# Low parts of B and C: a repeated product minus the high part in PSUM, copied by ScalarE, in place of VectorE's subtraction

## The chip, the cores and the metric

One core of a Trainium2 chip (trn2). The metric is the device time of one execution in microseconds (us); lower is better. TensorE, VectorE, ScalarE, GpSimd and SyncE each run their own list of instructions in order and meet through semaphores.

## What is computed

The reference is a network of two layers over x of shape 8 x 512 x 128, each `x + s * silu(g)` after a layer norm. In layer 0, `s` is a gated linear mix with an exponential decay over the sequence, and `g` a shared network plus 2 of 8 experts. In layer 1, `g` is again 2 of 8 experts, and `s` is a selective state-space scan, which is what the change touches:

```python
xp = jnp.einsum('blhd,ed->blhe', xh, Wx)
B_x = xp[..., DT_RANK:DT_RANK + D_STATE]
C_x = xp[..., DT_RANK + D_STATE:]
...
A_bar = jnp.exp(dt_t[..., None] * A[None, :, None, :])
h = A_bar * h + (dt_t * x_t)[..., None] * B_t[:, :, None, :]
y_t = jnp.einsum('bhdn,bhn->bhd', h, C_t)
```

There are 16 states, 16 heads of 8 channels, and the scan runs along the 512 tokens. B and C are small projections of the normalised x.

## The kernel before

One function, `plan()`, writes out the whole order of work by hand as a list of stages (`PLAN`), and each engine walks that same list and issues its own part of each stage. So within an engine the order is fixed, and a wait in one stage holds everything behind it on that engine.

Layer 1 runs batch by batch (8 batches b, 16 states n, step t = 16 b + n, so 128 steps). A step has on TensorE `spread_b(t+1)`, half a unit of expert work (`up`, lines 544 to 560, and `down`, lines 562 to 572; sometimes `turn`, a transpose of expert rows) and `spread_c(t)`; on VectorE `scan`, `m` (state times C) and `bx` (u times B), plus the copies of expert results (`take`, line 1121); on ScalarE the exponentials `abar` (line 794, for batches 0 to 2 one per step with a table load at line 788 each, later four or eight together), the experts' activations (line 718) and copies of the turned rows (lines 700 and 702); on GpSimd the sum over states, and gathers and scatters of expert rows.

B and C of a batch are made compact in four sets (`set b s`, s = 0 and 1 for B, 2 and 3 for C; each serves 8 states), each an fp32 product `wset[s] x x1T` of 128x512 into the one PSUM bank GM. A spread then copies a state's rows out to all channels by a product with the 0/1 matrix `pick`. As that product runs on fp32r operands, which carry fewer bits, each set is kept as a high part `bch` (ScalarE's rounded copy, `set_high`, line 785) and a low part `bcl` (`set_low`, line 1170), and each spread adds the two products (lines 591 and 592).

GM is shared: each of its users on TensorE waits until `gm_taken` says that the user before has been copied out (`bank_m`). Also `x1T`, `dt`, `logits1`, `rank`, `open` and `project` use it. `set_high` does not free GM, only `set_low` does.

In the plan a set and its low part stand about one step apart:

```python
put(b, 0, [[("set", b, 1)], [("lo", b, 1), ("set", b, 3)], [("lo", b, 3)]])
put(b, 2, [[("project", b - 1)]])
put(b, n, [[("dt", b + 1)], [("soft", b + 1), ("set", b + 1, 0)], [("lo", b + 1, 0), ("set", b + 1, 2)],
           [("lo", b + 1, 2), ("dtu", b + 1)]])
```

Batch 0 has sets 0 and 2 and their low parts ahead of the first step. So behind `lo b 0` stands `set b 2`, behind `lo b 1` stands `set b 3`, and behind `lo b 3` (from batch 1 on) `project b-1`: three of four low parts are followed at once by a GM user. Behind `lo b 2` stands `spread_b`. `soft` (lines 774 to 778) is a table load and three passes of ScalarE; `dtu` (lines 1160 to 1166) is four passes of VectorE.

Of the kernel before, what the change touches and what calls it, by code (L numbers as in the profile page):

```python
P, B, S, J, C, E, K = 128, 8, 512, 4, 4, 8, 2
# [203 lines left out]
GM_SETS = {s[1:]: i for i, s in enumerate(s for s in PLAN if s[0] == "set")}  # L205
# [10 lines left out]
def run(nc, ctx, dram):  # L216
# [6 lines left out]
    def sb(name, shape, dt=F32):  # L223
        return ctx.enter_context(nc.sbuf_tensor(name, shape, dt))
# [4 lines left out]
    def sem(name):  # L229
        return ctx.enter_context(nc.semaphore(name))  # L230
# [5 lines left out]
    PY, GX, GM = psum("PY"), psum("GX"), psum("GM")  # L236
# [15 lines left out]
    sw = sb("sw", [P, WROW])  # L252
    mask_h, wset, wt = sb("mask_h", [P, P]), sb("wset", [P, 4, P]), sb("wt", [P, P])
    pick = sb("pick", [P, HALF, P], F32R)
    wo, bout = sb("wo", [P, P]), sb("bout", [1, S])
    half16, zero, zseen = sb("half16", [P, 2 * JJ]), sb("zero", [P, BT * P]), sb("zseen", [P, E])

# [78 lines left out]
    x1_out = [sem(f"x1_out{i}") for i in range(2)]  # L336
    f_out = [sem(f"f_out{i}") for i in range(2)]
    ln_made, dt_made, u_made, abar_made = sem("ln_made"), sem("dt_made"), sem("u_made"), sem("abar_made")
    set_hi = sem("set_hi")
    b_done, c_done, bx_made, scan_made, m_made, y_sum = (  # L340
        sem("b_done"), sem("c_done"), sem("bx_made"), sem("scan_made"), sem("m_made"), sem("y_sum"))
    dve_own, act_own = sem("dve_own"), sem("act_own")
# [129 lines left out]
    def _(pe):  # L472
# [113 lines left out]
        def compact(b, s):  # L586
            bank_m("set", b, s)
            pe.matmul(GM[:, :], wset[:, s, :], x1T[b % 4][:, :], start=True, stop=True).then_inc(gm_done, 1)  # L588

        def spread(n, s, bank, done):  # L590
            pe.matmul(bank[:, :], pick[:, n % HALF, :], bch[:, s, :], start=True, stop=False)  # L591
            pe.matmul(bank[:, :], pick[:, n % HALF, :], bcl[:, s, :], start=False, stop=True).then_inc(done, 1)  # L592
# [30 lines left out]
        for stage, *a in PLAN:  # L623
            if stage == "xT":
                transpose_x(*a)
            elif stage == "nT":
                transpose_n(*a)
            elif stage == "turn":
                turn(*a)
            elif stage == "logits":  # L630
                logits(*a)
            elif stage == "rank":
                ranks(*a)
            elif stage == "r_in":
                attend("r_in", a[0], rin, wa[:, 2, :])
            elif stage == "v_in":
                attend("v_in", a[0], vin, wa[:, 3, :])
            elif stage == "open":
                counts(*a)
            elif stage == "up":  # L640
                if a == [0, 0]:
                    pe.wait_ge(wvo_made, 1)
                if a == [2 * GB, 0]:
                    pe.wait_ge(cst1_in, CST1)
                    pe.matmul(PB[0][:, 0:P], wx64[:, 0, :], wx64[:, 1, :], start=True, stop=True).then_inc(wt_done, 1)
                up(*a)
            elif stage == "down":
                down(*a)
            elif stage == "x1T":
                transpose_x1(*a)  # L650
            elif stage == "logits1":
                logits1(*a)
            elif stage == "dt":
                step_sizes(*a)
            elif stage == "set":
                compact(*a)
            elif stage == "spread_b":
                spread_b(*a)
            elif stage == "spread_c":
                spread_c(*a)  # L660
            elif stage == "project":
                project(*a)

    @block.scalar
    def _(act):
# [114 lines left out]
        def set_high(b, s):  # L780
# [3 lines left out]
                act.wait_ge(done, (b - 1) * NS + HALF * (s % 2 + 1))  # L784
            act.activation(bch[:, s, :], GM[:, :], ACT.Identity).then_inc(set_hi, 1)

        def decays(first, end):
            act.preload_act_table_set("natural_log_exp_and_others")  # L788
            for t in range(first, end):
                b, n = divmod(t, NS)  # L790
                act.wait_ge(dt_made, b + 1)
                if t >= AST:
                    act.wait_ge(scan_made, t - AST + 1)
                act.activation(abar[:, t % AST, :], dt[b % 2][:, :], ACT.Exp, scale=aneg[:, n:n + 1]).then_inc(abar_made, 1)  # L794
# [36 lines left out]
        for stage, *a in PLAN:  # L831
            if stage == "norm":
                scale_rows(*a)
            elif stage == "xT":
                take_xT(*a)
            elif stage == "nT":
                take_nT(*a)
            elif stage == "turn":
                take_rows(*a)
            elif stage == "logits":  # L840
                router_exp(*a)
            elif stage == "up":
                if a == [2 * GB, 0]:
                    act.wait_ge(cst1_in, CST1)
                    act.activation(aneg[:, :], cols1[:, CA:CA + NS], ACT.Exp).then_inc(a_made, 1)
                    act.activation(pick[:, :, :], picks[:, :, :], ACT.Identity).then_inc(pick_made, 1)
                hidden(*a)
            elif stage == "r_in":
                tanh_r(*a)
            elif stage == "weigh_a":  # L850
                weigh_first(0, *a)
            elif stage == "weigh_a2":
                weigh_first(1, *a)
            elif stage == "tanh":
                tanh_z(0, *a)
            elif stage == "tanh2":
                tanh_z(1, *a)
            elif stage == "xn1":
                normalise1(*a)
            elif stage == "x1T":  # L860
                take_x1T(*a)
            elif stage == "dt":
                step_parts(*a)
            elif stage == "soft":
                soft(*a)
            elif stage == "set":
                set_high(*a)
            elif stage == "abar":
                if a[0] == 0:
                    act.wait_ge(wset_made, 1)  # L870
                decays(*a)
            elif stage == "gate":
                gate(*a)
            elif stage == "project":
                take_s1(*a)
            elif stage == "zn":
                normalise2(*a)
# [80 lines left out]
    def _(dve):  # L958
# [206 lines left out]
            dve.wait_ge(dt_made, b + 1)  # L1165
            dve.tensor_tensor(u[b % 2][:, :], dt[b % 2][:, :], x1T[b % 4][:, :], ALU.mult).then_inc(u_made, 1)

        def set_low(b, s):
            dve.wait_ge(set_hi, GM_SETS[b, s] + 1)
            dve.tensor_tensor(bcl[:, s, :], GM[:, :], bch[:, s, :].bitcast(F32), ALU.subtract).then_inc(gm_taken, 1)  # L1170

        def state_in(t):
            b = t // NS
            dve.wait_ge(b_done, t + 1)
# [53 lines left out]
        for stage, *a in PLAN:  # L1228
            if stage == "stats":
                statistics(*a)  # L1230
            elif stage == "norm":
                normalise(*a)
            elif stage == "route":
                route(*a)
            elif stage == "route1":
                route1(*a)
            elif stage == "weight1":
                weight1(*a)
            elif stage == "place":
                place(*a)  # L1240
            elif stage == "open":
                table(*a)
            elif stage == "yslot":
                place_out(*a)
            elif stage == "mix":
                mix(*a)
            elif stage == "v_in":
                gated(*a)
            elif stage == "take":
                if a == [2 * GB]:  # L1250
                    dve.wait_ge(a_made, 1)
                    dve.wait_ge(wt_done, 1)
                    dve.tensor_scalar(aneg[:, :], aneg[:, :], -1.0, None, ALU.mult)
                    dve.tensor_tensor(wt[:, :], PB[0][:, 0:P], mask_h[:, :], ALU.mult)
                    dve.tensor_tensor(wset[:, :, :], wset[:, :, :], mask_h[:, None, :].to_broadcast([P, 4, P]),
                                      ALU.mult).then_inc(wset_made, 1)
                take(*a)
            elif stage == "weigh_b":
                experts(*a)
            elif stage == "weigh_b2":  # L1260
                experts2(*a)
            elif stage == "x1":
                first_out(*a)
            elif stage == "nmr1":
                shift1(*a)
            elif stage == "nmr2":
                shift2(*a)
            elif stage == "dtu":
                step_out(*a)
            elif stage == "lo":  # L1270
                set_low(*a)
            elif stage == "bx":
                state_in(*a)
            elif stage == "scan":
                state_scan(*a)
            elif stage == "m":
                state_out(*a)
            elif stage == "scale2":
                scale2(*a)
            elif stage == "out":  # L1280
                last_out(*a)
# [83 lines left out]
```

## Time and profile before

| | |
|---|---|
| median of 3 runs | 1039.61 us (1037.2 to 1045.07) |
| the profiled execution | 1036.71 us, of which the span is 1034.9 us |
| mean granted clock of TensorE | 0.872 of full |

The first 300 us are layer 0 for the most part, 300 to 900 us are the 128 steps of the scan with expert work between, and the last 135 us are the tail of gathers and outputs. Busy times are unions of intervals whose matmul ends are modelled, so a TensorE that is busy 80% is closer to full than it looks. In the chain of work that ended last, each piece lasts from the end of the piece before it, so a row there gives what an instruction adds in a stream, while the timeline shows its start and its modelled end.

### The profile page before, as it was taken

Reading aid. Unit: us, or ns where it says so; the run is one execution under the profiler, and the core shown is the slowest. Engines: PE = TensorE matmul, PEld = TensorE weight load, DVE = VectorE, ACT = ScalarE, POOL = GpSimd, SP = SyncE. Lnnn points to the kernel's source line nnn. Section 1 sums busy time; section 2 is a strip of 40 time slices with the busy share of each in tenths; the row PEclk is TensorE's granted clock in tenths of the full one; section 3 lists DMA queues with packets and bytes.
Section 4 is the critical chain, followed back from the end, with each engine's and each line's share of the span. In section 5 each row is a group of like instructions: output and inputs, shape, how many; then the busy total and the mean of one; then the engine's idle time right before and its main releaser. Section 6 shows DMA issues by size and latency. Waiting matters only on the chain.

```text
span 1034.9 us, 13953 instructions
## 1 busy us (share of the span) xinstructions
PE 716.7 (69%) x3956; PEld 602.6 (58%) x3956; DVE 617.4 (60%) x1403; ACT 537.0 (52%) x1037; POOL 438.6 (42%) x405
## 2 busy tenths in 40 slices
PE   1758588888347785989888688688688787885000
PEld 1647477777236674778666566677567666674000
DVE  3544243313133878779877688878695687883323
ACT  2322434433236778889787367555555666741112
POOL 2234215032433355357224655366544445534452
PEclk9888899899767999999999789889999898998555
DMA  8101435463222143335434254333343354442021
GB/s 266 58 26 51 143 128 189 124 191 118 76 84 72 39 130 96 112 115 159 121 118 131 90 145 136 95 106 117 121 132 128 119 149 136 152 128 87 25 69 33
DMA packets 81474, 116.83 MB, mean 113 GB/s; under 512 B 10868, under 2 KB 65397, under 8 KB 81398
## 3 DMA queue, kind: packets, MB, share of 16 engines
q1 hardware_dynamic: 72194, 98.89, 30.7%
q0 software_dynamic: 8192, 16.79, 5.1%
q8 instruction: 32, 0.52, 0.2%
q10 hardware_dynamic: 1012, 0.25, 0.1%
q14 instruction: 44, 0.36, 0.1%
HBM read 83.39 MB, written 32.51 MB: 112 GB/s over the span
## 4 chain that ended last, share of the span: by engine, by line
PE 38%; DVE 23%; issue 13%; ACT 12%; POOL 7%; DMA 3%; SPq 2%; DVEq 0%; ACTq 0%; POOLq 0%
PE PY L569 13%; PE PH L559 9%; POOL xin L924 5%; ACT abar L794 3%; PE GX L485 3%; DVE hb L1183 2%; DVE hb L1193 2%; PE GM L588 2%; PE PC L591 2%; PE PC L592 2%; DVE PB L1176 2%; DVE st L968 2%; DVE z L1128 1%; POOL rows_in L909 1%; PE PB L591 1%
## 5 line engine op out<-in xcount | busy, mean ns | idle before, releaser
L569 PE MATMUL PY<-wst,hid 128*128 128x128 f32 x1472 | 212.9, 291 | 81.8 <-DVE yb L1121 62.1
L569 PEld LDWEIGHTS PY<-wst,hid 128*128 128x128 f32 x1472 | 204.4, 205 | 108.0 <-issue 67.5
L935 POOL TENSOR_TENSOR y<-y,hb 128x512 f32<-128x512 f32 x120 | 153.3, 1277 | 230.8 <-DVE hb L1193 229.6
L718 ACT ACTIVATE hid<-PH,wst 128x256 f32<-128x256 f32 x368 | 153.2, 469 | 121.6 <-PE PH L559 121.3
L559 PE MATMUL PH<-xgT,wst 128*128 128x256 f32 x736 | 202.7, 400 | 8.3 <-ACT xgT L702 6.6
L909 POOL DMA_INDIRECT rows_in<-xr,slot x128 | 130.0, 1016 | 172.8 <-DVE slot L1058 103.3
L924 POOL DMA_INDIRECT xin<-rows_out,yslot x128 | 125.9, 984 | 115.6 <-issue 69.1
L559 PEld LDWEIGHTS PH<-xgT,wst 128*128 128x128 f32 x736 | 143.5, 202 | 33.4 <-issue 7.1
L1183 DVE TENSOR_TENSOR_SCAN hb<-abar,PB 128x512 f32<-128x512 f32 x128 | 155.7, 1217 | 2.5 <-DVE seen L1017 0.4
L1193 DVE TENSOR_TENSOR hb<-hb,PC 128x512 f32<-128x512 f32 x120 | 80.7, 672 | 46.2 <-PE PC L592 44.6
L1121 DVE TENSOR_TENSOR yb<-PY,wst 128x256 f32<-128x256 f32 x92 | 38.6, 419 | 71.7 <-PE PY L569 64.5
L591 PE MATMUL PC<-bch,pick 128*128 128x512 f32 x128 | 65.2, 510 | 20.7 <-DVE hb L1193 20.7
L788 ACT ACT_TABLE_LOAD x56 | 71.8, 1283 | 1.0
L591 PE MATMUL PB<-bch,pick 128*128 128x512 f32 x128 | 71.0, 555 | 0.0
L1176 DVE TENSOR_TENSOR PB<-rin,PB 128x512 f32<-128x512 f32 x64 | 44.1, 689 | 24.7 <-PE PB L592 24.6
L569 PE MATMUL PY<-sw,hid 128*128 128x128 f32 x256 | 39.6, 305 | 26.7 <-DVE sy L1121 26.7
L569 PEld LDWEIGHTS PY<-sw,hid 128*128 128x128 f32 x256 | 38.8, 221 | 32.0 <-issue 25.6
L1128 DVE SCALAR_TENSOR_TENSOR z<-xin,wgt 128x128 f32<-128x128 f32 x64 | 21.0, 389 | 56.1 <-ACT xin L732 56.0
L592 PE MATMUL PC<-bcl,pick 128*128 128x512 f32 x128 | 53.1, 415 | 0.0
L592 PE MATMUL PB<-bcl,pick 128*128 128x512 f32 x128 | 52.7, 411 | 0.0
L1176 DVE TENSOR_TENSOR PB<-tr,PB 128x512 f32<-128x512 f32 x64 | 44.1, 690 | 13.3 <-PE PB L592 13.0
L700 ACT ACTIVATE xgT<-GX,cols 128x256 f32<-128x256 f32 x46 | 21.8, 473 | 53.4 <-PE GX L485 53.3
(182 smaller groups left out, 1080.3 us busy)
## 6 DMA issues: line engine op xcount, KB each, us to landing
wst<-in_ew SPq DMA_DIRECT2D x92, 578.0 KB, 4.1
xg<-rows_in SPq DMA_DIRECT2D x92, 128.0 KB, 2.1
rows_out<-yb SPq DMA_DIRECT2D x92, 128.0 KB
rows_in<-zero SPq DMA_DIRECT2D x60, 128.0 KB, 1.9
xin<-in_x SPq DMA_DIRECT2D x8, 256.0 KB, 4.3
rows_in<-xr,slot POOLq DMA_INDIRECT x128
xres<-in_x SPq DMA_DIRECT2D x8, 256.0 KB, 4.6
xin<-rows_out,yslot POOLq DMA_INDIRECT x128
```

Of the source, the lines that this page charges most:

```text
L559: last = pe.matmul(PH[h][:, i * BLOCK:(i + 1) * BLOCK], w_first(w, 2 * h + i), x, start=True, stop=True)
L569: last = pe.matmul(PY[:, j * P:(j + 1) * P], hid[m % 2][c][:, j * P:(j + 1) * P], w_second(w, c), start=c == 0, stop=c == C - 1)
L591: pe.matmul(bank[:, :], pick[:, n % HALF, :], bch[:, s, :], start=True, stop=False)
L592: pe.matmul(bank[:, :], pick[:, n % HALF, :], bcl[:, s, :], start=False, stop=True).then_inc(done, 1)
L718: last = act.activation(hid[m % 2][c][:, :], PH[h][:, i * BLOCK:(i + 1) * BLOCK], ACT.Relu if layer0(m) or m not in ORD else ACT.Gelu, bia ...
L788: act.preload_act_table_set("natural_log_exp_and_others")
L909: pool.indirect_dma_start(xg_row[:, :], bass.IndirectOffsetOnAxis(ap=slot[layer][:, p, at:at + 1], axis=0), rows_of[:, c, :], None).then_i ...
L924: pool.indirect_dma_start(yt[r % 2][:, k, c, :], None, yg_row[o][:, :], bass.IndirectOffsetOnAxis(ap=yslot[layer][:, p, at:at + 1], axis=0 ...
L935: pool.tensor_tensor(y[b % 2][:, :], y[b % 2][:, :], hb[t % HST][:, :], ALU.add).then_inc(y_sum, 1)
L1176: dve.tensor_tensor(PB[t % 2][:, :], u[b % 2][:, :], PB[t % 2][:, :], ALU.mult).then_inc(bx_made, 1)
L1183: dve.tensor_tensor_scan(hb[t % HST][:, :], abar[:, t % AST, :], PB[t % 2][:, :], 0.0, ALU.mult, ALU.add).then_inc(scan_made, 1)
L1193: dve.tensor_tensor(out[:, :], hb[t % HST][:, :], PC[:, :], ALU.mult).then_inc(m_made, 1)
```

## The change

In place of VectorE's subtraction, TensorE does the set's fp32 product once more into GM, adds to it in PSUM the product of a negative identity matrix `nident` (fp32r) with `bch`, and ScalarE copies the sum out as `bcl`, which frees GM. The `lo` stages stay where they are in the plan, but are now TensorE's and ScalarE's. ScalarE makes `nident` once.

```diff
+    nident = sb("nident", [P, P], F32R)
...
-    set_hi = sem("set_hi")
+    set_hi, set_lo, nident_made = sem("set_hi"), sem("set_lo"), sem("nident_made")
...
+        def remainder(b, s):
+            if (b, s) == (0, 0):
+                pe.wait_ge(nident_made, 1)
+            pe.wait_ge(set_hi, GM_SETS[b, s] + 1)
+            pe.matmul(GM[:, :], wset[:, s, :], x1T[b % 4][:, :], start=True, stop=False)
+            pe.matmul(GM[:, :], nident[:, :], bch[:, s, :], start=False, stop=True).then_inc(set_lo, 1)
...
+            elif stage == "lo":
+                remainder(*a)
...
+        def set_low(b, s):
+            act.wait_ge(set_lo, GM_SETS[b, s] + 1)
+            act.activation(bcl[:, s, :], GM[:, :], ACT.Identity).then_inc(gm_taken, 1)
...
+                    act.activation(nident[:, :], ident[:, :], ACT.Identity, scale=-1.0).then_inc(nident_made, 1)
...
+            elif stage == "lo":
+                set_low(*a)
...
-        def set_low(b, s):
-            dve.wait_ge(set_hi, GM_SETS[b, s] + 1)
-            dve.tensor_tensor(bcl[:, s, :], GM[:, :], bch[:, s, :].bitcast(F32), ALU.subtract).then_inc(gm_taken, 1)
...
-            elif stage == "lo":
-                set_low(*a)
```

## Rows read from the trace of the kernel before

**Rows 1.** The page's busy times; one stretch: PE, PEld, DVE, ACT, POOL busy, clock, DMA
```profile
PE 716.7 (69%) x3956; PEld 602.6 (58%) x3956; DVE 617.4 (60%) x1403; ACT 537.0 (52%) x1037; POOL 438.6 (42%) x405
600.00:750.00 150.00, 119.79 (x635) 97.66 (x633) 121.66 (x264) 89.72 (x172) 83.68 (x76) 0.92 0.38 118
```
**Rows 2.** Groups by line and shape: low part, high part | busy us, mean ns | idle before
```profile
L1170 DVE TENSOR_TENSOR bcl<-GM,bch 128x512 fp32r<-128x512 f32 x32 | 22.0, 687 | 25.7 <-ACT bch L785 25.7
L785 ACT ACTIVATE bch<-GM 128x512 fp32r<-128x512 f32 x32 | 19.0, 594 | 17.8 <-PE GM L588 17.8
```
**Rows 3.** The chain in order of time, 712 to 728 us: start, us, what
```profile
717.83 0.23 PE PC L592
718.06 0.86 PE GM L588 x2
...
719.38 0.86 PE PH L559 x4
720.24 0.89 PE PY L569 x8
...
721.60 1.05 PE GM L613 x2
```
**Rows 4.** Timeline, 309 to 319 us: start, us, what [idle before, its releaser]
```profile
309.62 1.12 PE L588 MATMUL GM<-xn,wset 128*128 128x512 f32 x2 [1.36 <-ACT rl L770]
310.78 0.60 ACT L785 ACTIVATE bch<-GM 128x512 fp32r<-128x512 f32 x1 [1.21 <-PE GM L588]
311.41 0.69 DVE L1170 TENSOR_TENSOR bcl<-GM,bch 128x512 fp32r<-128x512 f32 x1 [7.37 <-ACT bch L785]
312.15 2.08 PE L588 MATMUL GM<-xn,wset 128*128 128x512 f32 x2 [1.41 <-DVE bcl L1170]
```
**Rows 5.** Timeline of ScalarE, 420 to 426 us
```profile
423.69 0.47 ACT L700 ACTIVATE xgT<-GX,cols 128x256 f32<-128x256 f32 x1
```
**Rows 6.** The chain in order of time, 418 to 430 us
```profile
422.89 0.86 PE GM L588 x2
```
**Rows 7.** Timeline, 460 to 478 us, around the low part of set 0 of batch 2
```profile
463.04 1.28 ACT L788 ACT_TABLE_LOAD   x1
...
463.80 1.13 PE L588 MATMUL GM<-xT,wset 128*128 128x512 f32 x2 [2.60 <-DVE bcl L1170]
...
465.68 0.59 ACT L785 ACTIVATE bch<-GM 128x512 fp32r<-128x512 f32 x1
465.70 0.69 DVE L1176 TENSOR_TENSOR PB<-tr,PB 128x512 f32<-128x512 f32 x1
```
**Rows 8.** Timeline, 683 to 692 us, the same of batch 5
```profile
683.91 1.12 PE L588 MATMUL GM<-xn,wset 128*128 128x512 f32 x2 [0.75 <-DVE bcl L1170]
...
685.17 0.60 ACT L785 ACTIVATE bch<-GM 128x512 fp32r<-128x512 f32 x1
...
691.63 0.50 PE L591 MATMUL PC<-bch,pick 128*128 128x512 f32 x1 [1.48 <-DVE hb L1193]
```
**Rows 9.** Timeline, the same of batch 4 (609 to 616 us) and of batch 7
```profile
613.05 0.39 ACT L702 ACTIVATE xgT<-GX 128x256 f32<-128x256 f32 x1
614.83 1.64 PE L588 MATMUL GM<-xn,wset 128*128 128x512 f32 x2 [3.94 <-DVE bcl L1170]
...
839.07 1.13 PE L588 MATMUL GM<-xT,wset 128*128 128x512 f32 x2 [1.03 <-DVE bcl L1170]
842.27 0.60 ACT L785 ACTIVATE bch<-GM 128x512 fp32r<-128x512 f32 x1
```
**Rows 10.** TensorE by stretches after a stall: length, busy us, granted clock, DMA share
```profile
464.00:468.00 4.00, 4.00 (x13) 0.64 0.15 51
...
528.00:532.00 4.00, 4.00 (x22) 1.00 0.10 33
```
**Rows 11.** The chain in order of time, 462 to 476 us
```profile
465.52 1.71 PE PH L559 x4
467.22 1.58 PE PY L569 x8
```

## The prediction

> **What bounds the kernel now.** I read the page first, then the busy times by stretches, then the chain of work that ended last, then the timeline around each of the 32 low parts, and last TensorE's clock after stalls. The page and the stretches say that no engine is full on average: in a stretch of the scan, 600 to 750 us, VectorE is busy 121.7 of 150 us, TensorE 119.8, ScalarE 89.7 [rows 1]. So the shares do not decide; the chain does. It shows two kinds of place. Around the low parts of sets 1 and 3 of a batch TensorE runs back to back and is itself the chain: a spread ends, and the next set's product or `project` follows without a gap [rows 3]. The same pattern stands in the chain at 12 low parts: of set 1 in batches 1, 2, 3, 5, 6 and 7, and of set 3 in batches 1 to 6. Around the low parts of sets 0 and 2 TensorE stands still, because `soft` keeps ScalarE from the high part, and the chain runs over ScalarE or VectorE [rows 7, 8]. The low part itself is cheap today: VectorE's 32 subtractions are busy 22.0 us and waited for the high part for 25.7 us [rows 2], and mostly off the chain.
>
> **What goes, what comes.** VectorE loses 32 subtractions of 687 ns [rows 2]. TensorE gains for each an fp32 product, which adds 0.86 us in a stream, and one fp32r product of 128x512, for which the trace has the second half of a spread, 0.23 us [rows 3]: 1.09 us, in all 35 us. ScalarE gains 32 copies like the high part's, 594 ns each [rows 2], 19 us. What is new above all is the **handoff**: a GM user behind a low part waited for a subtraction that was long done; now TensorE makes the remainder, waits for ScalarE's copy of it, and only then goes on. Worked out: 0.86 + 0.23 for the products; 0.04 to ScalarE's start (its high-part copy starts 310.78, the product ends 309.62 + 1.12 = 310.74); 0.60 copy; 0.05 to TensorE's next start (312.15 after 312.10) [rows 4]; and the next product starts on an empty array, 1.12 instead of 0.86 [rows 3, 4], so 0.26 more. That is 2.04 us, of which TensorE works 1.09 and stands 0.95.
>
> *Sets 1 and 3.* A whole step lies between set and low part here and ScalarE is not behind, so the high part is ready. Is ScalarE free when the remainder ends? At batch 1 the row ahead of the place ends at 423.69 + 0.47 = 424.16 [rows 5]; the remainder, begun where the set's product stands in the stream today, 422.89 [rows 6], would be done at 422.89 + 1.09 + 0.04 = 424.0. ScalarE is free 0.1 to 0.2 later, but the high part that it makes next waits for the handoff too. That is within the error, so I add nothing; if it is later still, see the rivals. A full handoff on the chain at `lo b 1` in six batches and at `lo b 3` in six (batches 1 to 6): 12 x 2.04 = 24.5. In batches 0 and 4 the chain at `lo b 1` held VectorE's own subtraction, which goes: 2 x (2.04 - 0.69) = 2.7. `lo 0 3` has a spread behind it, no GM user: 1.1. `lo 7 3` lies beside a chain that has gone over to ScalarE and VectorE: nothing, at most 2.0. Sum 28.3 us.
>
> *Sets 0 and 2, batches 1 to 7.* The wait for the high part stays, but moves from VectorE to TensorE, which anyway stood there. Behind the high part ScalarE has in its list the next step's table load, exponential and activations, before it comes to the low copy. In batch 2 it is through with those at 465.68; today it then makes the next high part. Now it copies the low part there until about 466.3, and set 2's product starts at 466.3 instead of 463.80: 2.5 us later [rows 7]; likewise in batches 1 and 3. In batch 5 the same gives 685.17 + 0.60 + 0.05 - 683.91 = 1.9 [rows 8], and in 6. In batch 4 VectorE was late with other work; the copy could be made at 613.44 and the product start at 614.1 instead of 614.83: 0.7 gained. In batch 7, 842.27 + 0.65 - 839.07 = 3.85 lost [rows 9]. Then TensorE pays 1.1 more for `lo b 2`. But the stretch behind has slack: in batch 5 TensorE stands 1.48 us for VectorE at 691.63 [rows 8], and the like in batches 1, 3 and 6. VectorE, rid of subtraction and wait, comes to `bx` sooner, yet must wait there for the spread behind set 2's product, which is late by those same 2.5 or 1.9 us: in batch 2 the spread is ready at about 468.0 against `bx` today at 465.70 [rows 7], so `dtu` behind it is 2.3 later less the 0.6 to 0.7 of the subtraction that no longer stands between: 1.7. Taking in each batch the later of the two paths: 2.0, 2.5 and 1.7 for batches 1 to 3; 0.4 for 4 (0.7 gained, 1.1 paid); 1.5 and 1.1 for 5 and 6; 1.0 for 7, where VectorE's output work covers most. Sum 10.2; bounds 4 (VectorE's relief used in full) and 22 (nothing absorbed: 14.3 + 7.7).
>
> *Batch 0, sets 0 and 2,* ahead of the first step with little beside them. Today VectorE subtracts (311.41) while ScalarE goes straight on to `soft` [rows 4]; now one whole handoff stands ahead of `soft` on ScalarE, and most of the second is hidden behind experts: 2.5. `nident` is one small copy, 0.3.
>
> **Sum.** 28.3 + 10.2 + 2.5 + 0.3 = 41.3 us on the profiled execution's 1036.7 gives 1078. Its time lies 2.9 us under the median of the runs, 1039.6, which with 41.3 gives 1081. I say 1080.
>
> Nothing on the queues of SyncE and GpSimd moves in their lists; they wait with the rest. What is costed at nothing is VectorE's 22 us: they are gained only where VectorE sets the pace, and there TensorE's later spread takes it back.
>
> **A rule on the clock.** After the 2.60 us stall of batch 2 the granted clock was 0.64 in the stretch behind it, after the like stall of batch 3 it was 1.00 [rows 10]; TensorE had stood idle both times, and the slow one paid 1.71 for the `up` that takes 0.86 in the stream [rows 3, 11]; the levels between which it moved are 1.2 and 2.4 GHz. The new stalls in batches 1, 3, 5, 6 and 7 are longer in sum, broken by one remainder.
>
> The Trainium skill, "TensorE: Matmul & The Clock Gate", section "HAM oscillation — how this bites in real kernels", warns that idle gaps between matmul bursts send the array back to half rate. By that rule each longer stall could cost a slow stretch; by the row of batch 3 none need. The trace bears it out half.
>
> **Rivals.**
> 1. *ScalarE or the clock makes it worse.* If each of the five other stalls brings one slow stretch like that of batch 2, it costs (1.71 - 0.86) + (1.58 - 0.89) and a little for the spreads, 1.7 each [rows 3, 11], 8.5 in all; if ScalarE is one table load late (1.28 [rows 7]) at the six handoffs of sets 1 and 3 in batches 0 to 2, 7.7. Either gives 1089, both 1097. For it: ScalarE has no margin in batch 1 [rows 5], and one of two like stalls was followed by the low clock [rows 10]. Against it: ScalarE mostly waits for TensorE, and both shift together. 17%.
> 2. *The handoffs are hidden.* If TensorE's stand of 0.95 finds slack nearby each time and only the products count, on about 24 places, 24 x 1.09 = 26, or less where VectorE's relief is used: 1055 to 1066. Against it: the chain runs through TensorE with no gap [rows 3]. 20%.
> 3. *Other side: VectorE sets the pace and the relief pays.* VectorE is the busier engine in 600 to 750 us [rows 1]. If its list is what all wait for, 22.0 us go from it and up to 25.7 of waiting, while 35 us of products fall into TensorE's idle 30 us per 150 [rows 1]. At best all 22 come off the time: 1018. It decides once the added work and handoffs on the chain cost less than the 0.69 that a subtraction gives back, per low part. Of the chain around the low parts the subtraction makes few pieces, which I summed to 6 us, so even full success there is worth 6: 1034. 4%.
> 4. *A wash*, gains and losses within 1%: 5%.
>
> The forecast case itself, 54%, has the range 1067 to 1088. A measurement of this kernel can tell about 1% from no change, that is 10 us. Slower by over 1%: 0.54 + 0.17 + 0.20 = 0.91; within 1%: 0.05; faster: 0.04. For 8 in 10 I take in the upper half of rival 2 and most of rival 1: 1060 to 1096.
>
> **What would show it.** Right: line 1170's group gone, VectorE busy near 595; TensorE busy up by 30 to 40 us; a new group of products of `nident` and `bch` x32; in the view of waits the products of sets 2 and 3 and of `project` waiting for ScalarE's `bcl`, about 0.65 us each at sets 1 and 3; set 2's product 2.5 us after today's place in batches 1 to 3. Wrong: the products behind a low part start without idle time (rival 2); clock under 0.9 in the stretches from 300 to 900, or ScalarE starting the low copy more than 0.1 us after the remainder in sets 1 and 3 (rival 1); a chain that no longer runs through TensorE at sets 1 and 3 (rival 3).

## The result, and the profile after

| | before | after |
|---|---|---|
| median of the runs beside each other | 1040.94 us (4 runs, 1037.2 to 1045.07) | 1073.37 us (4 runs, 1071.9 to 1074.61) |
| ratio, 95% interval | | 1.031, 1.0267 to 1.0353 |
| span of the profiled execution | 1034.9 us | 1071.6 us |
| granted clock of TensorE | 0.872 | 0.877 |

The change makes the kernel 3.1% slower: 32.4 us between the medians, 36.7 us between the two profiled spans. The forecast was 1080 us with a range of 1060 to 1096, so the time lies inside, 7 us under the forecast.

The page of after: busy times, the chain's shares by engine, and the stretch 600 to 750 us.

```profile
PE 760.2 (71%) x4052; PEld 621.2 (58%) x4052; DVE 596.4 (56%) x1371; ACT 556.3 (52%) x1070; POOL 438.4 (41%) x405
...
PE 44%; DVE 17%; ACT 16%; issue 12%; POOL 7%; DMA 2%; SPq 2%; ACTq 0%; DVEq 0%; POOLq 0%
...
600.00:750.00 150.00, 124.66 (x636) 97.87 (x635) 118.42 (x257) 88.34 (x176) 84.01 (x77) 0.93 0.37 113
```

The same share line of the page of before:

```profile
PE 38%; DVE 23%; issue 13%; ACT 12%; POOL 7%; DMA 3%; SPq 2%; DVEq 0%; ACTq 0%; POOLq 0%
```

Against [rows 1] TensorE is busy 43.5 us more, VectorE 21.0 us less, ScalarE 19.3 us more. In 600 to 750 us TensorE has become the busier one. The chain moved the same way: TensorE from 38% to 44%, ScalarE from 12% to 16%, VectorE from 23% down to 17%.

Groups by line and shape of after (the remainder's second product, the low copy, the high copy, the first product of `project`):

```profile
L596 PE MATMUL GM<-bch,nident 128*128 128x512 f32 x32 | 27.7, 866 | 0.0
L799 ACT ACTIVATE bcl<-GM 128x512 fp32r<-128x512 f32 x32 | 19.1, 597 | 25.7 <-PE GM L596 25.6
L795 ACT ACTIVATE bch<-GM 128x512 fp32r<-128x512 f32 x32 | 19.0, 594 | 28.7 <-PE GM L589 28.7
L621 PE MATMUL GM<-bout,ones 1*128 1x512 f32 x16 | 8.8, 626 | 5.5 <-ACT bcl L799 5.5
```

The low copy costs what the high copy costs, 597 ns, and took the place of L1170's subtraction [rows 2]. The waits of after (engine, line and what it waited for: us in total, times, longest):

```profile
DVE PB L1189 <- PE PB L600: 91.7, 45, 7.0
PE PY L570 <- DVE yb L1138: 50.9, 28, 5.4
PE GM L589 <- ACT bcl L799: 17.9, 16, 3.2
PE GM L595 <- ACT bch L795: 10.1, 8, 3.0
PE GM L621 <- ACT bcl L799: 5.5, 7, 0.8
```

and of before:

```profile
PE PY L569 <- DVE yb L1121: 62.1, 30, 6.8
DVE PB L1176 <- PE PB L592: 37.6, 36, 6.8
...
PE GM L588 <- DVE bcl L1170: 18.0, 10, 3.9
```

VectorE's relief mostly turned into waiting: at `bx` it waits 91.7 us for the B spread where it waited 37.6. At GM TensorE waited 18.0 us for the subtraction; now it waits 17.9 and 5.5 us for the low copy and 10.1 for the high one, 33.5 together. The seven waits before `project` are 0.79 each.

Now one place of sets 1 and 3. The chain of after, 743 to 752 us, batch 5 (start, us, what), where [rows 3] has the same place before:

```profile
743.09 0.86 PE GM L595 x2
743.94 0.25 PE GM L596
744.19 0.02 issue
744.22 0.61 ACT bcl L799
744.82 0.04 issue
744.87 1.12 PE GM L589 x2
745.99 0.24 PE PB L599
...
748.68 0.86 PE GM L595 x2
749.54 0.24 PE GM L596
...
749.80 0.61 ACT bcl L799
...
750.54 1.09 PE GM L621 x2
```

In the order of before, set 3's product would have stood behind the spread and been done at 743.09 + 0.86 = 743.95. It is done at 745.99, 2.04 us later, the sum of the forecast. The same happens 5 us on, ahead of `project`.

A place of sets 0 and 2, the timeline of after around `lo 2 0` (start, us, what, in brackets the idle time and who ended it), against [rows 7]:

```profile
472.20 0.58 ACT L795 ACTIVATE bch<-GM 128x512 fp32r<-128x512 f32 x1
472.80 1.28 ACT L802 ACT_TABLE_LOAD   x1
472.83 1.37 PE L595 MATMUL GM<-xT,wset 128*128 128x512 f32 x2 [1.88 <-ACT bch L795]
...
475.43 0.59 ACT L799 ACTIVATE bcl<-GM 128x512 fp32r<-128x512 f32 x1
476.08 2.08 PE L589 MATMUL GM<-xT,wset 128*128 128x512 f32 x2 [1.45 <-ACT bcl L799]
```

The one stall of 2.60 us has become 1.88 and 1.45 us, with the remainder between, because ScalarE has a table load and two activations in its list before the low copy. TensorE reached set 0 of this batch 9.75 us later than before, and set 2 12.28 later: 2.53 lost, where the forecast had 2.5.

**TensorE's clock** behind set 2's product. By stretches (length, busy times, granted clock, DMA), after, in batches 1, 2, 3, 5 and 7:

```profile
398.00:402.00 4.00, 3.98 (x8) 2.54 (x9) 1.01 (x2) 1.84 (x2) 0.96 (x1) 0.51 0.58 196
476.00:480.00 4.00, 3.92 (x7) 2.51 (x8) 0.96 (x2) 1.82 (x3) 1.97 (x3) 0.50 0.47 179
549.00:553.00 4.00, 4.00 (x11) 2.61 (x12) 1.14 (x2) 1.96 (x3) 0.00 (x0) 0.61 0.24 95
713.00:717.00 4.00, 4.00 (x21) 3.24 (x22) 2.31 (x4) 1.82 (x4) 1.83 (x2) 1.00 0.59 200
876.00:880.00 4.00, 4.00 (x11) 2.67 (x11) 3.05 (x6) 0.66 (x2) 1.28 (x1) 0.57 0.56 164
```

and before, batches 1 and 7 (batches 2 and 3 stand in [rows 10]):

```profile
392.00:396.00 4.00, 4.00 (x21) 3.24 (x22) 3.96 (x7) 3.96 (x7) 2.15 (x2) 1.00 0.11 37
...
839.00:843.00 4.00, 2.49 (x8) 1.44 (x8) 2.68 (x5) 3.96 (x7) 0.94 (x1) 1.00 0.06 18
```

In batches 1, 3 and 7 the clock was full before and is near half after; in 5 and 6, where the stalls are short, it stayed full. Elsewhere it moved both ways. Behind `project` in batches 2 and 3 it fell too: 510 to 515 us of after has 0.66 where the same work of before, 492 to 497 us, has 1.00, and TensorE loses 1.65 and 1.66 us there. Other stretches gained (below, steps 56 to 60), and over 300 to 900 us the mean is 0.92 in both.

**Where the 36.7 us are.** From the starts of the same stages on TensorE in the two traces, after minus before:

| place | forecast | traces |
|---|---|---|
| ahead of layer 1's first set (`nident` and layer 0) | 0.3 | +1.4 |
| batch 0, sets 0 and 2 | 2.5 | 0.0 |
| sets 1 and 3, from the spread ahead of `lo b 1` to the one behind `project` (batch 0: behind `lo 0 3`) | 28.3 | +29.2 |
| sets 0 and 2, from `dt` to the spread of the next batch's first step, batches 1 to 7 | 10.2 | +11.9 |
| everything between these places | 0 | -5.8 |
| sum | 41.3 | +36.7 |

The batches of the third row, 0 to 7: +2.50, +3.95, +3.97, +3.97, +2.97, +3.96, +3.94, +3.95. In batches 0 and 4 TensorE had stood idle ahead of set 3 before the change too (0.17 and 0.72 us), so a handoff adds less there. The batches of the fourth row, 1 to 7: +3.83, +3.10, +3.89, +0.24, -1.83, +1.04, +1.60.

### The profile page after: what moved, and what is told of

Read it like the earlier page. It is cut to its first block, busy times and chain, and to the rows that moved or that the text cites. A ratio compares the mean times of both kernels' runs of the same rounds, so it can differ in the third digit from the quotient of the medians.

```text
span 1071.6 us, 14147 instructions
## 1 busy us (share of the span) xinstructions
PE 760.2 (71%) x4052; PEld 621.2 (58%) x4052; DVE 596.4 (56%) x1371; ACT 556.3 (52%) x1070; POOL 438.4 (41%) x405
## 4 chain that ended last, share of the span: by engine, by line
PE 44%; DVE 17%; ACT 16%; issue 12%; POOL 7%; DMA 2%; SPq 2%; ACTq 0%; DVEq 0%; POOLq 0%
PE PY L570 13%; PE PH L560 10%; POOL xin L941 4%; ACT abar L808 4%; PE GX L486 3%; PE GM L589 3%; PE GM L595 2%; PE PC L599 2%; PE PC L600 2%; PE PB L599 2%; PE PB L600 2%; ACT L802 2%; ACT hid L728 2%; POOL rows_in L926 1%; ACT L728 1%
## 5 line engine op out<-in xcount | busy, mean ns | idle before, releaser
L570 PE MATMUL PY<-wst,hid 128*128 128x128 f32 x1472 | 210.2, 289 | 71.2 <-DVE yb L1138 50.9
L570 PEld LDWEIGHTS PY<-wst,hid 128*128 128x128 f32 x1472 | 202.2, 203 | 96.8 <-issue 57.3
L560 PEld LDWEIGHTS PH<-xgT,wst 128*128 128x128 f32 x736 | 145.7, 205 | 32.5 <-issue 7.1
L570 PEld LDWEIGHTS PY<-sw,hid 128*128 128x128 f32 x256 | 38.7, 220 | 28.3 <-issue 25.9
```

Of the source, the lines that this page charges most:

```text
L560: last = pe.matmul(PH[h][:, i * BLOCK:(i + 1) * BLOCK], w_first(w, 2 * h + i), x, start=True, stop=True)
L570: last = pe.matmul(PY[:, j * P:(j + 1) * P], hid[m % 2][c][:, j * P:(j + 1) * P], w_second(w, c), start=c == 0, stop=c == C - 1)
```

## The experiments

Each run stands against runs of the kernel before on the same chip; ratios carry 95% intervals.

**1. The handoff without its neighbour.** In after, set 3 and its low part move half a step on and `project` one and a half, so that a spread and expert work stand between GM's users.

```diff
-        put(b, 0, [[("set", b, 1)], [("lo", b, 1), ("set", b, 3)], [("lo", b, 3)]])
+        put(b, 0, [[("set", b, 1)], [("lo", b, 1)]])
+        mid[b * NS + 2], mid[b * NS + 3] = ("set", b, 3), ("lo", b, 3)
...
-            put(b, 2, [[("project", b - 1)]])
+            mid[b * NS + 4] = ("project", b - 1)
...
+        if t in mid:
+            go(mid[t])
```

> The changed kernel with the same work, but the GM user behind a low part moved half a step away: set 3 stands behind the experts of the next step instead of straight behind low part 1, low part 3 behind the experts of the step after, project behind those of the step after that. Theory (a low part costs its products plus a handoff in which TensorE stands 0.95 us, at 15 places of sets 1 and 3): the standing goes, the products stay, 15 x 0.95 = 14 us less than the changed kernel, so about 1059, ratio to before 1.018. Rival (only the products cost, the handoff finds slack): as the changed kernel, 1073, ratio 1.031.

Measured: 1053.71 us, ratio 1.0111 (1.0075 to 1.0147); 19.7 us under the change. The timeline of this kernel in batch 5, at `lo 5 1`:

```profile
730.43 1.02 PE L598 MATMUL GM<-xn,wset 128*128 128x512 f32 x2
730.89 0.80 PE L599 MATMUL GM<-bch,nident 128*128 128x512 f32 x1
731.52 0.39 PE L602 MATMUL PB<-bch,pick 128*128 128x512 f32 x1
731.72 0.60 ACT L802 ACTIVATE bcl<-GM 128x512 fp32r<-128x512 f32 x1 [1.18 <-PE GM L599]
...
733.73 1.02 PE L592 MATMUL GM<-xn,wset 128*128 128x512 f32 x2
```

TensorE goes straight on with the spread while ScalarE copies; set 3's product starts with no idle time. So the place is the cause of the stand. But 19.7 is more than the 14 us that the stands sum to and that the theory expected, and the new order may be worth something by itself. That needs the control, number 2.

**2. The control: the same spacing in the kernel before.**

> Control for the rearrangement: the kernel before with the GM users of sets 1 and 3 moved half a step away, as in the first experiment. Theory (there it removed handoffs, of which the kernel before has none at these sets): within 5 us of the kernel before, ratio 0.995 to 1.005. Rival (the place of set 3 and project gains by itself): 10 us or more faster, ratio under 0.99.

Measured: 1024.93, ratio 0.9885 (0.983 to 0.9941). The theory that it changes nothing fell: the order alone gains some 12 us (6 to 18). Of run 1's gain only the rest belongs to the handoffs: 1.0111 / 0.9885 = 1.023 against 1.031, 8 us, with an error of about 8 either way when the three intervals are put together. In this kernel's waits, four rows that shrank against before:

```profile
DVE PB L1179 <- PE PB L595: 27.1, 27, 6.9
PE PC L594 <- DVE hb L1196: 15.9, 11, 3.8
ACT rv L807 <- PE GM L619: 12.5, 4, 6.0
PE PY L572 <- ACT hid L721: 12.3, 6, 3.7
```

In before the same four were 37.6, 20.7, 20.6 and 19.7. Between steps 16 and 127 its scans gain 17 us on before, 2 to 4 in most batches. Which of the moved stages does it was not tried. With run 10, which has the same spacing, it is the fastest kernel here that computes everything, with VectorE's subtraction left in it.

**3. The repeated product taken out.** After without the fp32 product in the remainder: GM holds minus the high part alone.

```diff
-            pe.matmul(GM[:, :], wset[:, s, :], x1T[b % 4][:, :], start=True, stop=False)
-            pe.matmul(GM[:, :], nident[:, :], bch[:, s, :], start=False, stop=True).then_inc(set_lo, 1)
+            pe.matmul(GM[:, :], nident[:, :], bch[:, s, :], start=True, stop=True).then_inc(set_lo, 1)
```

> The changed kernel without the repeated fp32 product: the remainder is the product of nident and bch alone, so bcl holds minus the high part; the handoff with its waits and ScalarE's copy stay. Theory (each product adds its 0.86 us where TensorE is the chain): 15 places of sets 1 and 3 and the one of batch 0, 16 x 0.86 = 14 us, and 0 to 5 more at sets 0 and 2, so 1054 to 1060, ratio about 1.015. Rival (the waits alone cost, the product fills idle time of TensorE): within 5 us of the changed kernel.

Measured: 1064.41, ratio 1.0234 (1.0202 to 1.0266), over the 1054 to 1060 of the theory. Only 9 us come back of 32 x 0.86 = 27.5 us of work. With the repeated product gone three quarters of the loss stay (2.34% of 3.1%), so the waits and what is left of the work, the product of `nident`, are enough for those. It does not follow that the product costs only a quarter: where it is taken out, TensorE waits longer for the low copy (26.6 us at the sets in place of 17.9).

**4. The work without the waits.** The kernel before, with an fp32 and an fp32r product more ahead of each set's own.

```diff
...
+            pe.matmul(GM[:, :], wset[:, s, :], x1T[b % 4][:, :], start=True, stop=True)
+            pe.matmul(GM[:, :], pick[:, 0, :], pick[:, 0:4, :].rearrange("p n m -> p (n m)"), start=True, stop=True)
             pe.matmul(GM[:, :], wset[:, s, :], x1T[b % 4][:, :], start=True, stop=True).then_inc(gm_done, 1)
```

> The kernel before, with the same 1.09 us of TensorE work (an fp32 product and an fp32r product of 128x512) added to each set ahead of its own product, with no new wait and VectorE's subtraction kept. Theory: TensorE's work alone costs 16 places x 1.09 = 17 us at sets 1 and 3, and up to 8 at sets 0 and 2 where it delays the high part: 1040 + 17 to 25, ratio 1.016 to 1.024. Rival (work falls into idle time, only waits cost): under 5 us. Rival (the handoff costs nothing): 1.031, as the changed kernel.

Measured: 1060.91, ratio 1.018 (1.0123 to 1.0236), as expected: 19 us of the 35 us added show. Here VectorE keeps its subtraction, and part of the work vanishes all the same, into TensorE's idle time: in the two profiled executions TensorE is busy 35.3 us more (752.0), the span grows by 22.7, and so TensorE's idle time shrinks by 12.6.

**5. The relief alone.** The kernel before with no subtraction: `bcl` is zero, made once by ScalarE (not in the lines shown), so the spreads add nothing to the high part. The high copy frees GM, one subtraction earlier than before.

```diff
-            act.activation(bch[:, s, :], GM[:, :], ACT.Identity).then_inc(set_hi, 1)
+            act.activation(bch[:, s, :], GM[:, :], ACT.Identity).then_inc(gm_taken, 1)
...
-            dve.wait_ge(set_hi, GM_SETS[b, s] + 1)
-            dve.tensor_tensor(bcl[:, s, :], GM[:, :], bch[:, s, :].bitcast(F32), ALU.subtract).then_inc(gm_taken, 1)
+            pass
...
```

> The kernel before without VectorE's 32 subtractions: bcl is zero, made once by ScalarE, and the high part's copy frees GM. This is the most that relief of VectorE alone can bring. Theory (the subtraction is seldom on the chain, but its waits hold TensorE and VectorE at sets 0 and 2): 6 to 14 us faster, ratio 0.987 to 0.994. Rival (VectorE sets the pace): 22 us or more faster, ratio under 0.98. Rival (it is hidden everywhere): under 3 us.

Measured: 1023.79, ratio 0.9833 (0.9795 to 0.9871), 17 us faster, more than expected. Its TensorE stalls at `down` for VectorE hardly changed (60.7 us against 62.1). Its scans get ahead bit by bit, and by 5.5 us over steps 68 to 84. So the subtraction and the waits that hang on it do cost time, which rival 3 of the forecast put at 6 us at most. It is not VectorE's relief alone: TensorE's own wait at the sets fell from 18.0 to 8.2 us, as GM comes free earlier, and this run cannot tell the two apart.

**6. ScalarE's load alone.** The kernel before with one ScalarE pass of 128x512 more per low part.

```diff
+        def extra(b, s):
+            act.wait_ge(set_hi, GM_SETS[b, s] + 1)
+            act.activation(spare[:, :], bch[:, s, :].bitcast(F32), ACT.Identity)
...
```

> The kernel before with one more pass of ScalarE over 128x512 at each low part (it copies the high part to a buffer that nobody reads), and nothing else. Theory (ScalarE's 19 us lie in its waits for TensorE): 0 to 4 us slower, ratio 1.000 to 1.004. Rival (ScalarE has no room in batches 0 to 3, where it loads a table each step): 6 us or more, ratio above 1.006.

Measured: 1039.86 beside 1040.06, ratio 1.0008 (0.9986 to 1.0031). The 32 passes, 20.0 us of ScalarE, cost nothing where nobody waits for them.

**7. The copy on VectorE.** After, with the sum copied by VectorE.

```diff
-            act.activation(bcl[:, s, :], GM[:, :], ACT.Identity).then_inc(gm_taken, 1)
+            dve.tensor_copy(bcl[:, s, :], GM[:, :]).then_inc(gm_taken, 1)
...
```

> The changed kernel with the sum copied out of PSUM by VectorE in place of ScalarE; TensorE's part is the same. Theory (what costs is that TensorE stands until anyone has copied; at sets 0 and 2 ScalarE came late by a table load and activations, which VectorE does not, at sets 1 and 3 VectorE is not waiting at the place as ScalarE was): sets 0 and 2 up to 1.3 us better in six batches, sets 1 and 3 0 to 1 worse at 15 places: 1068 to 1082, ratio 1.025 to 1.040. Rival (ScalarE's copy itself is what costs): under 1060.

Measured: 1114.03, ratio 1.0708 (1.0655 to 1.0762), more than twice the loss of the change, and outside what was expected. Of this kernel the group of the copy, then the timeline at a low part of set 1:

```profile
L1181 DVE CAST bcl<-GM 128x512 fp32r<-128x512 f32 x32 | 22.1, 691 | 102.4 <-PE GM L596 102.4
```

```profile
769.57 0.69 DVE L1187 TENSOR_TENSOR PB<-tr,PB 128x512 f32<-128x512 f32 x1
...
771.91 0.80 PE L596 MATMUL GM<-bch,nident 128*128 128x512 f32 x1
772.75 0.69 DVE L1181 CAST bcl<-GM 128x512 fp32r<-128x512 f32 x1 [2.49 <-PE GM L596]
773.36 1.21 DVE L1194 TENSOR_TENSOR_SCAN hb<-abar,PB 128x512 f32<-128x512 f32 x1
773.50 1.13 PE L589 MATMUL GM<-xn,wset 128*128 128x512 f32 x2 [0.78 <-DVE bcl L1181]
```

VectorE stands 102.4 us before its 32 copies. Here it has made `bx` by 770.26, then waits 2.49 us for the remainder, and only behind the copy comes the scan, at 773.36. TensorE's own wait at set 3, 0.78 us, is little more than the 0.69 of the change. What grew is VectorE's waiting: at its copies and at `bx` together 102.4 + 32.6 = 135.0 us, against 91.7 at `bx` in after. That is 43 us more, and this kernel is 41 us slower than the change. That the scans behind the copies carry the delay on to the end is read from this one place. The Trainium skill, "TensorE: Matmul & The Clock Gate", section "Architectural detail: the array is 16× 32×32, not 1× 128×128", says of ScalarE's and VectorE's queues that they are strict FIFO; this trace agrees.

**8. The high copy ahead of `soft`.** At sets 0 and 2 TensorE stalls because ScalarE does `soft` first. In the kernel before:

```diff
-            put(b, n, [[("dt", b + 1)], [("soft", b + 1), ("set", b + 1, 0)], [("lo", b + 1, 0), ("set", b + 1, 2)],
+            put(b, n, [[("dt", b + 1)], [("set", b + 1, 0), ("soft", b + 1)], [("lo", b + 1, 0), ("set", b + 1, 2)],
```

> The kernel before with one swap in the plan: the high part of set 0 is copied by ScalarE ahead of soft (a table load and three passes) in place of behind it. TensorE's and VectorE's lists stay the same. Theory (the stall at sets 0 and 2 is the wait for the high part behind soft: 1 to 4 us in batches 1 to 7, part of it absorbed): 6 to 14 us faster, ratio 0.987 to 0.994. Rival (the exponential of soft, not the high part, is what the chain waits for there): within 3 us.

Measured: 1035.3 beside 1040.06, ratio 0.9955 (0.9931 to 0.9979): a real gain, and less than expected.

**9 and 10. Both moves together.** The edits of runs 1 and 8, first both in after:

> The changed kernel with both rearrangements: the GM users of sets 1 and 3 moved half a step away from their low parts, and the high part of set 0 ahead of soft. Theory: the gains add: 1053.7 of the first alone, less 6 to 14: 1040 to 1048, ratio 1.000 to 1.006. Rival (the swap gains nothing where ScalarE must also copy the low part): 1054, ratio 1.011.

Measured: 1057.76, ratio 1.0185 (1.0122 to 1.0248), no better than the spacing alone (1.0111): the gains do not add. Then both in before:

> The kernel before with both rearrangements. Theory: as the swap alone, 1035, ratio 0.992 to 0.998. Rival (the moved GM users gain by themselves): under 0.990.

Measured: 1024.8, ratio 0.9877 (0.9826 to 0.9928), the same as the spacing alone (0.9885). The swap of run 8 adds nothing once the spacing is there.

**11 and 12. The change by halves.** The new low part for sets 1 and 3 only, then for sets 0 and 2 only; the other two keep VectorE's subtraction.

```diff
+NEW = (1, 3)
...
+            elif stage == "lo" and a[1] in NEW:
+                remainder(*a)
...
+            elif stage == "lo" and a[1] not in NEW:
+                subtract(*a)
...
```

> The changed kernel with the new low part for sets 1 and 3 alone; sets 0 and 2 keep VectorE's subtraction. Theory (full handoffs of 2.04 us at 14 places and 2.5 in batch 0, next to nothing absorbed): 26 to 31 us over the kernel before, ratio 1.025 to 1.030. Rival (all four sets cost the same, each half of the 32 us): 16 us, ratio 1.015.

> The changed kernel with the new low part for sets 0 and 2 alone; sets 1 and 3 keep VectorE's subtraction. The prediction's term here was 12.7 us (10.2 and 2.5 for batch 0). Theory (the trace after puts it at about 5, as stalls behind take the rest): 3 to 8 us over the kernel before, ratio 1.003 to 1.008. Rival (the term was right and something else gave back): 10 to 14 us, ratio 1.010 to 1.013.

Measured: sets 1 and 3 give 1063.03, ratio 1.0221 (1.0168 to 1.0275); sets 0 and 2 give 1046.07, ratio 1.0085 (1.0057 to 1.0113). The halves add up to the whole: 2.2% and 0.85% against 3.1%. In us, on 1038.02: 23 (17 to 29) and 9 (6 to 12). The first is under the 26 to 31 expected, though its interval reaches into them; the second is just over the 3 to 8.

## Why the prediction came out as it did

**Right, with its size.** The handoff of 2.04 us at a GM user straight behind a low part: 1.94 us to set 3 in all eight batches and 2.03 to `project` in all seven. That ScalarE is free in time there: the low copy starts 0.03 us after the remainder (743.94 + 0.25, then 744.22). That sets 0 and 2 delay set 2's product by 2.5 us in batches 1 to 3, 1.9 in batches 5 and 6 and 3.85 in batch 7, and advance it in batch 4 (the traces: 2.5, 1.9, 3.85, and 0.9 gained). That sets 1 and 3 carry most of the loss: 23 of 32 us by the halves. What should be seen in the profile was seen: VectorE 596.4 us busy, the low copy's waits at set 3 and `project`, and TensorE 43.5 up, which is 3.5 over the stated band. That the time came out 7 us from the forecast is in part luck: misses of opposite sign cancelled, as follows.

**The step that failed** is the sum itself: it has no term for the stretches between the low parts. The forecast put them at nothing, together with VectorE's 22 us, "there TensorE's later spread takes it back". The places I costed gave 42.5 us, 1.4 + 0.0 + 29.2 + 11.9, against 41.3; between them 5.8 us came back. The largest piece is 5.3 us between the spreads of steps 56 and 60. That stretch before, and the stall in it:

```profile
580.00:600.00 20.00, 14.67 (x62) 12.68 (x63) 16.71 (x28) 5.34 (x13) 11.31 (x11) 0.74 0.39 111
581.80 2.05 PE L569 MATMUL PY<-wst,hid 128*128 128x128 f32 x8 [3.38 <-DVE yb L1121]
```

and after, the same work:

```profile
604.00:624.00 20.00, 15.56 (x85) 13.33 (x84) 17.47 (x33) 7.38 (x19) 13.93 (x13) 0.91 0.47 135
607.69 1.13 PE L570 MATMUL PY<-wst,hid 128*128 128x128 f32 x8 [1.20 <-DVE yb L1138]
```

TensorE waits there 1.20 us for VectorE's `yb` where it waited 3.38, and what follows runs at the full rate where it ran at half: the granted clock is 1.00 in 608 to 612 us of after and 0.50 in 582 to 588 us of before. So 2.2 us are the shorter stall and most of the other 3.1 the clock. VectorE's relief is not needed for this. Between the same two spreads run 5, with the subtraction gone and no work added on TensorE, gets 0.0 us back, while run 6, which adds a pass of ScalarE and nothing else, gets 4.0, run 8 gets 5.1 and run 4 gets 2.5. A shift in who comes when is enough, and the slow stretch may be particular to the one trace of before. Whether the change uses any of run 5's 17 us elsewhere stays open. Nor did all stretches give back: the two behind `project` in batches 2 and 3 took 3.3 us through the clock.

The halves agree in direction with sums that were too high: sets 1 and 3 cost 23 us (17 to 29) in place of 28.3, which that interval still holds, and sets 0 and 2 with batch 0 cost 9 (6 to 12) in place of 12.7.

**Smaller misses.** `lo 7 3`, costed at nothing, delayed `project` by its full 1.9, of which 0.8 was back a step later. Batch 0's sets 0 and 2 were costed at 2.5 and are hidden before the first spread. Batches 1 and 3 cost 3.8 and 3.9 at sets 0 and 2, where the forecast had 2.0 and 1.7.

**The rivals.** *The first* held in one part. The clock: behind set 2's product it fell in batches 1, 3 and 7, which had been full, and in batches 1 and 3 the loss over the forecast is 1.8 and 2.2, near the 1.7 that a slow stretch was priced at, and so are the 1.65 and 1.66 behind `project` in batches 2 and 3, which no term had. The mean over 300 to 900 us did not fall, so the mark I had set for it (under 0.9) was too coarse to show it. Its other part, ScalarE a table load late at sets 1 and 3, was not seen. Of the rule of the Trainium skill that the forecast weighed ("TensorE: Matmul & The Clock Gate", section "HAM oscillation — how this bites in real kernels"), the trace again agrees in part: the idle places of batches 1, 3 and 7 (3.04 and 1.00; 1.87 and 1.89; 3.23 us) were followed by near half rate, that of batch 5 (1.28 us) was not. *The second*, that the stand is hidden and only work counts, is not fully excluded. Against it: the stand is in the trace at all 15 places with 0.69 to 0.79 us each, and the repeated product is worth 9 us in its place (run 3), not 27.5. But by runs 1 and 2 the stands on the chain are worth 8 us, and the error of 8 excludes neither nothing nor the 14 they sum to. *The third* fell for the whole change, since its gain needs the subtraction gone and nothing in its place; but its size was underrated, 17 us and not 6, with GM's earlier release in the 17. *The wash* fell.

**What stays open.** Work alone costs 19 us (run 4), the subtraction's absence alone gives 17 (run 5), and the whole costs 32. If the pieces could be summed, some 30 us would lie in the new order of waits (remainder behind the high part, GM behind the low copy) and in GM's later release. That they can be summed was not shown: the halves of runs 11 and 12 add up, but the parts of runs 3, 9 and 10 do not. Of these, spacing recovers about 8. Nor is it known which of the stages moved in run 2 gains its 12 us.

## What to carry to other kernels

When a step of work moves from one engine to two others, price the chain of handoffs between them at the place where the next user of the same PSUM bank stands: here 2.04 us a time, of which the new work is 1.09. If the bank's next user can stand half a step away or more, move it, and run that same move on the old kernel as a control, because it may gain by itself, as here. Give the copy to the engine that already waits for its producer and holds up nobody: one more pass of ScalarE cost nothing (run 6), and the copy on VectorE in place of ScalarE cost 41 us more (run 7), though each takes 0.6 to 0.7 us. And before a gain is put down to a relief, look whether a run without the relief has it in the same stretch.

## What the runs showed that I had not expected

- The order of stages alone was worth 1.1% in the kernel before (0.9885), more than any saving of work tried in that kernel except the whole subtraction (0.9833).
- One stall of 3.38 us in the trace of before, with the half rate behind it, was worth 5 us. Runs 6 and 8, which changed neither TensorE's nor VectorE's list of work, lost most of it, and run 5, with less work on VectorE, kept it.
- Taking 27.5 us of TensorE work out of the change gave 9 us; putting 35 us into the kernel before cost 19.
- A stall broken in two by a product did not keep TensorE's clock up: 1.87 and 1.89 us of idle time with the remainder between them were followed by 0.61 in batch 3, where before the one stall of that place, as long as batch 2's 2.60, was followed by 1.00.
